# Two heads' Toeplitz rows in one transfer, the last convolution in two groups, and head splits on GpSimd

**Profiler page.** One profiled execution on the slowest core, in us unless ns is written; L12 is line 12 of the kernel. 1 busy time (PEld: TensorE's weight loads), 2 busy tenths in 40 slices (PEclk: granted clock), 3 DMA queues, 4 the chain that ended last, 5 costly groups with the idle time before them and its releaser, 6 DMA issues.

```text
span 176.7 us, 3755 instructions; the slowest of 8 cores (173.8 to 176.7 us)
## 1 busy us (share of the span) xinstructions
PE 166.4 (94%) x1261; PEld 151.2 (86%) x1262; DVE 128.0 (72%) x256; ACT 110.4 (63%) x228; POOL 5.8 (3%) x30
## 2 busy tenths in 40 slices
PE   6768998999999999999999999999999999999980
PEld 1223498999999999999999999999999999998770
DVE  3789676878999997963699966696666677104584
ACT  3549455688599999977484775516654856315172
POOL 3540000000000000000000000000000000000000
PEclk9999999999999999999999999999999999999999
DMA  2572819999965557787299999635730000000003
GB/s 27 127 301 66 213 22 278 273 314 319 361 208 182 178 184 237 267 267 271 69 313 284 269 336 344 244 98 221 265 127 0 4 0 0 0 0 2 4 0 119
DMA packets 6372, 30.00 MB, mean 170 GB/s; under 512 B 1362, under 2 KB 1618, under 8 KB 4690
## 3 DMA queue, kind: packets, MB, share of 16 engines
q1 hardware_dynamic: 5922, 27.67, 49.4%
q10 hardware_dynamic: 432, 2.10, 3.4%
HBM read 29.22 MB, written 0.54 MB: 169 GB/s over the span
## 4 chain that ended last, share of the span: by engine, by line
PE 68%; DMA 11%; DVE 8%; issue 5%; ACT 4%; SPq 1%; DVEq 0%; ACTq 0%
PE bank L395 23%; PE bank L397 23%; PE bank L396 23%; DMA w_raw<-w 5%; DMA t_raw<-kern 4%; DVE w_raw L862 2%; DVE w_low L871 1%; DMA kern<-k_f 1%; SPq L313 1%; DMA par_sb<-par 1%; ACT w_raw L620 1%; DVE exp_f L821 1%; ACT y_b L799 1%; ACT v_f L793 0%; DVE exp_mag_f L821 0%
## 5 line engine op out<-in xcount | busy, mean ns | idle before, releaser
L871 DVE TENSOR_TENSOR w_low<-w_raw,w_high 128x512 fp32r<-128x512 f32 (+3 forms) x53 | 58.4, 1115 | 12.5 <-ACT w_high L637 12.2
L637 ACT ACTIVATE w_high<-w_raw 128x512 fp32r<-128x512 f32 (+3 forms) x53 | 50.0, 967 | 5.0 <-DVE w_raw L862 3.1
L395 PE MATMUL bank<-y_hi,w_high 128*128 128x256 f32 x112 | 31.7, 283 | 0.6 <-DVE y_lo L1015 0.5
L397 PE MATMUL bank<-y_hi,w_low 128*128 128x256 f32 x112 | 31.5, 281 | 0.0
L396 PE MATMUL bank<-y_lo,w_high 128*128 128x256 f32 x112 | 31.5, 281 | 0.0
L395 PE MATMUL bank<-a_hi,w_high 128*128 128x256 f32 x104 | 29.3, 281 | 0.0
L397 PE MATMUL bank<-a_hi,w_low 128*128 128x256 f32 x104 | 29.2, 281 | 0.0
L396 PE MATMUL bank<-a_lo,w_high 128*128 128x256 f32 x104 | 29.2, 280 | 0.0
L698 ACT ACTIVATE h_hi<-act_f 128x256 fp32r<-128x256 f32 x25 | 10.3, 412 | 21.2 <-DVE act_f L1045 21.2
L395 PEld LDWEIGHTS bank<-y_hi,w_high 128*128 128x128 f32 x112 | 21.1, 189 | 1.0 <-issue 1.0
L397 PE MATMUL bank<-h_hi,w_low 128*128 128x256 f32 x78 | 21.9, 281 | 0.0
(11 more groups left out here) (176 smaller groups left out, 288.3 us busy)
## 6 DMA issues: line engine op xcount, KB each, us to landing
w_raw<-w SPq DMA_DIRECT2D x11, 1152.0 KB, 7.8
w_raw<-w SPq DMA_DIRECT2D x12, 768.0 KB, 8.6
w_raw<-w ACTq DMA_DIRECT2D x2, 768.0 KB, 10.8
t_raw<-kern SPq DMA_DIRECT2D x4, 256.0 KB, 5.5
w_raw<-wa SPq DMA_DIRECT2D x1, 1024.0 KB, 6.2
w_t<-wq SPq DMA_DIRECT2D x1, 1024.0 KB, 14.7
x_r<-x_rev ACTq DMA_DIRECT2D x1, 512.0 KB, 6.3
x_n<-x_nat SPq DMA_DIRECT2D x1, 512.0 KB, 17.0
```

The source lines that it names most:

```text
L395: pe.matmul(out_ap, st_hi, mv_hi, start=start, stop=False, skip_group_check=True)
L397: return pe.matmul(out_ap, st_lo, mv_hi, start=False, stop=stop, skip_group_check=True)
L637: act.activation(high(n, cols), raw(n, cols), ACT.Copy).then_inc(w_hi_done[part], 1)
L871: dve.tensor_tensor(low(n, cols), raw(n, cols), high(n, cols).bitcast(F32), ALU.subtract).then_inc(w_lo_done[part], 1)
```

**Timings so far.**

- time, median of 3 runs: 179.98 us (178.04 to 180.1)
- the profiled execution, its own time: 178.44 us
- its span, slowest core: 176.7 us (all cores 173.8 to 176.7)
- TensorE matmul busy: 166.4 us, 94% of the span
- VectorE busy: 128.0 us, 72%
- ScalarE busy: 110.4 us, 63%
- GpSimd busy: 5.8 us, 3%
- granted TensorE clock, mean of each core: 0.994 to 1.0

**Reference program.**

```python
# x: [64 batch, 32 heads, 512]
# layer 0, condition: a causal convolution with a kernel K built from 64 complex states per head
P = dtA[:, :, None] * jnp.arange(length)
K = 2.0 * jnp.einsum('hn,hnl->hl', Ct, jnp.exp(P)).real
y = irfft(rfft(u, n=2*L) * rfft(K, n=2*L)) [..., :L] + u * D[:, None]
y = y * (arange(L) < length)          # per batch entry
# layer 0, FFN: silu(y @ w1.T) * (y @ w3.T) @ w2.T, block-scaled weights, 512 -> 1792 -> 512; x += result
# layer 1: a second gated FFN (512 -> 1376 -> 512) with low-rank terms, then a ternary linear layer with gelu
```

**Change tried.** Heads 1 and 2 are read with one transfer whose rows run through both, gap included (639 + 512 elements, 4604 B); heads 0 and 3 keep their own. The last head's convolution is accumulated in two banks, output blocks 0 and 1 first, then 2 and 3. The eight filler matmuls ahead of chunk 0 are left out. Chunk 0 takes blocks 0 and 1 for gate and up, then blocks 2 and 3. GpSimd subtracts `y_lo` for heads 0 to 2 in place of VectorE. `r_f` gets another place in SBUF.

```diff
-TOEPLITZ = [(h, slice(0, L)) for h in range(HPC)]
+TOGETHER = [(0, 1), (1, 3), (3, 4)]
+T_AT = [0, L, L + KROW, 2 * L + KROW]
+LOWER, UPPER = slice(0, KB // 2), slice(KB // 2, KB)
...
+    LAST_SUMS = [bank[5], bank[6]]
...
-            for i, (h, at) in enumerate(TOEPLITZ):
-                sp.dma_start(t_raw[:, h, at], bass.AP(tensor=kern.tensor, offset=h * KROW + at.start,
-                                                      ap=[[COPIES, P // COPIES], [HPC * KROW + 1, COPIES], [1, at.stop - at.start]])).then_inc(in_t[i], 16)
+            for i, (first, end) in enumerate(TOGETHER):
+                run = (end - first - 1) * KROW + L
+                shifted_rows = bass.AP(tensor=kern.tensor, offset=first * KROW, ap=[[COPIES, P // COPIES], [HPC * KROW + 1, COPIES], [1, run]])
+                sp.dma_start(t_raw[:, T_AT[first]:T_AT[first] + run], shifted_rows).then_inc(in_t[i], 16)
...
+            for h in range(HPC - 1):                                    # GpSimd
+                y, y_high, y_low = (by_head(t[:])[:, :, h] for t in (y_f, y_hi, y_lo))
+                pool.wait_ge(y_high_done, h + 1)
+                pool.tensor_tensor(y_low, y, y_high.bitcast(F32), ALU.subtract).then_inc(y_low_done, 1)
...
+            for ks, place in zip((LOWER, UPPER), LAST_SUMS):            # TensorE, the last head
+                for lag_part, ready, xs in ((lag_high, t_high, (a_hi4, a_lo4)), (lag_low, t_low, (a_hi4,))):
+                    pe.wait_ge(ready, HPC)
+                    for d in range(ks.stop):
+                        at = max(d, ks.start)
+                        for x in xs:
+                            last = pe.matmul(place[:, ...], lag_part(HPC - 1, d), x[:, at - d:ks.stop - d, HPC - 1], ...)
+                last.then_inc(last_sums_done, 1)
...
+            def first_gate_up():
+                pe.wait_ge(y_low_done, HPC - 1)
+                for i, ks in enumerate((range(KB)[LOWER], range(KB)[UPPER])):
+                    pe.wait_ge(y_split, i + 1)
+                    for w in range(2):
+                        for k in ks:
+                            at = block(w * KB + k)
+                            last = mm3(gu_bank(0, w), high(0, at), low(0, at), y_hi[:, k], y_lo[:, k], w == 0 and k == 0, k == KB - 1)
...
-            keep_busy(IDLE, BUSY_MASK)
...
+            def mask_last(i, ks):                                       # VectorE
+                y, y_high, y_low = (by_head(t[:])[:, ks, HPC - 1] for t in (y_f, y_hi, y_lo))
+                sums = LAST_SUMS[i][:, 0:KB // 2 * BATCH].rearrange("p (k b) -> p k b", b=BATCH)
+                dve.wait_ge(last_sums_done, i + 1)
+                step(dve.tensor_tensor(y, sums, cmask[:, ks], ALU.mult))
+                after(step(dve.tensor_tensor(y_high, sums, cmask[:, ks], ALU.mult)))
+                dve.tensor_tensor(y_low, y, y_high.bitcast(F32), ALU.subtract).then_inc(y_split, 1)
...
-            dve.wait_ge(y_high_done, 1)
-            mask_low(0)
             mask(2)
-            dve.wait_ge(y_high_done, 2)
-            mask_low(1)
-            dve.wait_ge(y_high_done, 3)
-            mask_low(2)
...
+            mask_last(0, LOWER)
+            mask_last(1, UPPER)
```

More of the change, by code:

```diff
@@ L77 @@
 BUSY_RATES, BUSY_H, BUSY_THETA, BUSY_TABLES = 6, 6, 5, 4
-BUSY_WRITE, BUSY_READ, BUSY_MASK = 11, 22, 8
+BUSY_WRITE, BUSY_READ = 11, 22
+LOWER, UPPER = slice(0, KB // 2), slice(KB // 2, KB)
 C_LAGM = 0
@@ L184, in build @@
     with ExitStack() as early:
-        t_raw = early.enter_context(nc.sbuf_tensor("t_raw", [P, HPC, L], F32))
+        t_raw = early.enter_context(nc.sbuf_tensor("t_raw", [P, T_AT[-1] + L], F32))
     with ExitStack() as early:
-        t_lo = early.enter_context(nc.sbuf_tensor("t_lo", [P, HPC, L], F32R))
+        t_lo = early.enter_context(nc.sbuf_tensor("t_lo", [P, T_AT[-1] + L], F32R))
         t_hi = early.enter_context(nc.sbuf_tensor("t_hi", [P, HPC, L], F32R))
@@ L192, in build @@
     w_q = sb("w_q", [P, KB, L], BF16)
+    r_f = sb("r_f", [P, 2, RB, TOK])
     idx_i, idx_f = sb("idx_i", [P, BATCH], I32), sb("idx_f", [P, BATCH])
     lmask = sb("lmask", [P, RB, BATCH])
-    r_f = sb("r_f", [P, 2, RB, TOK])
     r_hi = sb("r_hi", [P, 2, RB, TOK], F32R)
@@ L220, in build @@
     in_w = [sem(f"in_w{i}") for i in range(RING)]
-    in_t = [sem(f"in_t{i}") for i in range(len(TOEPLITZ))]
+    in_t = [sem(f"in_t{i}") for i in range(len(TOGETHER))]
     kern_zero, kern_in, out_done = sem("kern_zero"), sem("kern_in"), sem("out_done")
@@ L226, in build @@
         "consts_set", "lag0_zero", "ones_set", "lag0_ready", "den_ready", "h_ready", "versed_ready", "coef_parts", "rates_ready", "turns_ready", "small_sines", "theta_linear", "theta_ready", "trig_ready"))
-    tables_ready, pk_done, kf_ready, xr_hi, xr_lo, t_high, t_low, conv_done, masked, y_high_done, y_split = (sem(n) for n in (
-        "tables_ready", "pk_done", "kf_ready", "xr_hi", "xr_lo", "t_high", "t_low", "conv_done", "masked", "y_high_done", "y_split"))
+    tables_ready, pk_done, kf_ready, xr_hi, xr_lo, t_high, t_low, conv_done, last_sums_done, masked, y_high_done, y_low_done, y_split = (sem(n) for n in (
+        "tables_ready", "pk_done", "kf_ready", "xr_hi", "xr_lo", "t_high", "t_low", "conv_done", "last_sums_done", "masked", "y_high_done", "y_low_done", "y_split"))
     w_scaled, w_half_scaled, w_dn_scaled, w_used = sem("w_scaled"), sem("w_half_scaled"), sem("w_dn_scaled"), sem("w_used")
@@ L284, in down_parts, with lag_high, lag_low @@
         return range(c + 2 - (c == TWO_AHEAD), min(c + 3, SLOT_A))
+    def lag_high(h, d):
+        return t_hi[:, h, block(d)]
+    def lag_low(h, d):
+        return t_lo[:, T_AT[h] + d * P:T_AT[h] + (d + 1) * P]
     def by_head(t):
@@ L311, in _ @@
             sp.wait_ge(kern_in, 16)
-            for i, (h, at) in enumerate(TOEPLITZ):
-                sp.dma_start(t_raw[:, h, at], bass.AP(tensor=kern.tensor, offset=h * KROW + at.start,
-                                                      ap=[[COPIES, P // COPIES], [HPC * KROW + 1, COPIES], [1, at.stop - at.start]])).then_inc(in_t[i], 16)
-            for i in range(len(TOEPLITZ)):
+            for i, (first, end) in enumerate(TOGETHER):
+                run = (end - first - 1) * KROW + L
+                shifted_rows = bass.AP(tensor=kern.tensor, offset=first * KROW, ap=[[COPIES, P // COPIES], [HPC * KROW + 1, COPIES], [1, run]])
+                sp.dma_start(t_raw[:, T_AT[first]:T_AT[first] + run], shifted_rows).then_inc(in_t[i], 16)
+            for i in range(len(TOGETHER)):
                 sp.wait_ge(in_t[i], 16)
@@ L431, in _ @@
             pe.wait_ge(xr_lo, 1)
-            arrivals = {(h, at.start): i + 1 for i, (h, at) in enumerate(TOEPLITZ)}
-            for h in range(HPC):
+            for h in range(HPC - 1):
                 sums = CONV[h][:, 0:KB * BATCH].rearrange("p (k b) -> p k b", b=BATCH)
[L436 to L440, removed]
+                pe.wait_ge(t_high, h + 1)
@@ L442, in _ @@
                 for d in range(KB):
-                    lag_block(d, t_hi, a_hi4, t_high)
-                    lag_block(d, t_hi, a_lo4, t_high)
+                    pe.matmul(sums[:, d:KB], lag_high(h, d), a_hi4[:, 0:KB - d, h], start=d == 0, stop=False, skip_group_check=True)
+                    pe.matmul(sums[:, d:KB], lag_high(h, d), a_lo4[:, 0:KB - d, h], start=False, stop=False, skip_group_check=True)
+                pe.wait_ge(t_low, h + 1)
                 for d in range(KB):
-                    last = lag_block(d, t_lo, a_hi4, t_low, d == KB - 1)
+                    last = pe.matmul(sums[:, d:KB], lag_low(h, d), a_hi4[:, 0:KB - d, h], start=False, stop=d == KB - 1, skip_group_check=True)
@@ L447, in _ @@
                 last.then_inc(conv_done, 1)
-            def gate_up(n, c, mv_hi, mv_lo, halves=None):
+            for ks, place in zip((LOWER, UPPER), LAST_SUMS):
[4 more added lines that the diff above has]
+                        for x in xs:
+                            last = pe.matmul(place[:, (at - ks.start) * BATCH:(ks.stop - ks.start) * BATCH].rearrange("p (k b) -> p k b", b=BATCH),
+                                             lag_part(HPC - 1, d), x[:, at - d:ks.stop - d, HPC - 1],
+                                             start=(d == 0 and x is a_hi4 and ready is t_high),
+                                             stop=(d == ks.stop - 1 and ready is t_low), skip_group_check=True)
+                last.then_inc(last_sums_done, 1)
@@ L451, in gate_up @@
+            def gate_up(n, c, mv_hi, mv_lo):
                 for w in range(2):
@@ L454, in gate_up @@
                     for k in range(KB):
-                        if halves is not None and w == 0 and k % (KB // 2) == 0:
-                            pe.wait_ge(halves, k // (KB // 2) + 1)
                         at = block(w * KB + k)
@@ L459, in gate_up @@
                                    w == 0 and k == 0, k == KB - 1)
+                return last
+            def first_gate_up():
```

(21 more changed lines are left out.)

**Outcome.** Change in run time: +0.7%.

| | before | changed |
|---|---|---|
| time, median of 20 runs each | 178.8 us | 179.8 us |
| ratio of the changed kernel to the one before, 95% interval | | 1.007 (1.0047 to 1.0093) |
| profiled execution, spans of the cores | 173.8 to 176.7 us | 176.0 to 177.6 us |
| mean of the eight spans | 175.47 us | 176.90 us |

What follows compares the result with a forecast made beforehand. The matrix engine was taken as the limit from chunk 0's start. Gains of 0.2 + 0.4 = 0.6 us took 179.98 us to 179.4 us, leaned to 179.2 us for the lowest run; range 177.3 to 180.5 us.

Steps and rivals of the forecast that it cites:

- only what comes before chunk 0: From chunk 0's start at 28.43 us the matrix engine is the limit, so only time brought forward before it can gain.
- 0.2 us kept of an earlier chunk 0: Before 47.44 us: of chunk 0's 0.7 us earlier start, the matrix engine keeps about 0.2 us.
- 0.4 us from rows that land earlier: Toeplitz rows' transfers: one issue of 0.60 us goes, but queues are busy and 508 B more move, so 0.4 us gained.
- the eight filler matmuls as 1.19 us: Ahead of chunk 0: eight filler matmuls of 1.19 us leave the matrix engine.
- Chunk 0 was to start 0.7 us earlier: Start of the first gate and up projections: estimated 0.7 us earlier, near 27.7 us.
- The six matmuls more: Ahead of chunk 0: six more matmuls at about 0.12 us each cost 0.7 us in all.
- VectorE's masks do overlap: Last head's convolution: low sums are ready six matmuls after its rows, so VectorE masks them while the other twelve run.
- the strongest way to a slower kernel: GpSimd's splits before chunk 0: several times VectorE's 0.42 us each, chunk 0 some 2 us late, about 182 us.
- an early chunk 0 would meet late weights: Up to 47.44 us: an early matrix engine meets the same weights, so most of the 0.7 us is not kept.

**Why the prediction was wrong.**

It forecast 179.2 us: 0.6 us less than the 179.98 us then known as the time before, and a little less again because of the lowest run. Measured over 20 runs each, the kernel went from 178.8 to 179.8 us, a ratio of 1.007 (1.0047 to 1.0093). The step that failed is its premise that only what comes before chunk 0 (the first gate and up projections) can change the time. The sum held two gains there, 0.2 us kept of an earlier chunk 0 and 0.4 us from rows that land earlier, and put the end of the program and the clock at nothing. The end of the program cost 0.66 us, more than both gains together, and chunk 0 did not start earlier.

**The main cause is the end of the program.** The joint transfer takes one issue and one wait out of SyncE's program, which becomes 81 instructions long in place of 83. With that, an instruction fetch of 8,192 B that used to fall near 130 us, where SyncE has over 40 us to wait, falls at about 175 us, while the second of the two outputs is under way. That output is issued 0.22 us later after the last VectorE addition and takes 0.42 us longer to land, so that the time from this addition to the end is 3.14 us in place of 2.48 us on average, and longer on every core. Two waits put back on SyncE, on semaphores long set, moved the fetch back, gave 2.55 us and brought the ratio from 1.007 to 1.0016 (0.9980 to 1.0051). Two waits taken out of the kernel before, with nothing else changed, gave 3.13 us and made the eight cores' spans 0.56 us longer on average (standard error 0.09 us). That the length of SyncE's program does it is shown so. Why SyncE issues late, and whether the output's packets wait behind the fetch's, is not shown.

The Trainium skill, in "Runtime: NRT & Kernel Launch", section "Instruction fetch mechanics", says that sequencers fetch their programs in blocks over a DMA queue of their own and that crossing a block boundary is mostly hidden. The trace agrees for the fetch near 130 us, in a wait of over 40 us; the crossing is not hidden at the end, where the tail is 0.66 us longer with it.

**A second cause, in part argued, is the clock.** The prediction counted the eight filler matmuls as 1.19 us that leave the matrix engine. They ran while it waited for VectorE anyway: in the changed kernel, putting them back delays chunk 0 by 0.37 us. Without them the engine runs the last head's narrow matmuls, idles 0.5 us and begins chunk 0, and on some cores it then gets half its clock (1.2 of 2.4 GHz) for 3.41 us; the core that did so in the profile took 10.07 us from chunk 0 to the first down projection in place of about 8.6 us. In the profiles of the changed kernel and of the one with the SyncE waits added, the clock fell within 0.4 us of chunk 0's start on 3 of 16 cores; in four profiles of kernels with the fillers it fell there on none of 32. Why only some cores lose it is not shown, as all of them idle 0.5 us. A mean clock of 0.990 or less was found in 27 of 152 core executions of the changed kernel, against 10 of 384 of the kernel before, and in 3 of 80 with the fillers alone put back; nearly every execution (17 of 19) of the changed kernel had such a core, and in 11 of 19 it was the slowest. What this adds to the time is not separated: with the fillers alone put back the ratio was 1.0027 (0.9992 to 1.0062), whose interval overlaps that of the changed kernel, and with the SyncE waits put back but the low clocks left it was 1.0016 already.

**Chunk 0 was to start 0.7 us earlier.** Counted from the first Toeplitz issue it started 0.37 us later on average (12.49 against 12.12 us). With the SyncE waits added it was 12.30 us, with two waits taken out of the kernel before 12.44 us, so it was not earlier, and that it was later is not firm. The six matmuls more were sized right (0.65 us, 0.7 us forecast), and VectorE's masks do overlap; but since the fillers had run in a wait, what was gained after the last convolution's start is only 0.17 us (2.67 against 2.84 us from there to chunk 0). Head 1, which now lands with head 2, began its convolution 7.10 us after the first issue in place of 6.53 us; in three other profiles with the joint transfer it was 6.59 to 6.76 us, and with two waits taken out of the kernel before 6.59 us, so this is not firm either.

**The rows were to land 0.4 us earlier.** The weight loads, which wait for the rows, were issued 7.23 us after the first Toeplitz issue in the changed profile, 7.62 us when the joint transfer was the only change, and 7.70 us in the kernel before; with two waits taken out of the kernel before it was 8.11 us. That leans the forecast way, but the interval varies by 2 us among the cores of one execution, and nothing of it reached chunk 0. No firm gain.

**GpSimd was named as the strongest way to a slower kernel,** at several times VectorE's 0.42 us. It takes 0.73 us for most splits (at most 1.12 us), and the matrix engine does wait for it last, but only 0.5 us; with the splits back on VectorE chunk 0 began no sooner after the convolution (0.50 to 0.78 us on seven cores), and the ratio was 1.0131 (1.0083 to 1.0179), with low clocks in 14 of 32. The side was right, the mechanism wrong.

**That an early chunk 0 would meet late weights,** and so keep only 0.2 us, was not tested, as chunk 0 was never early. It was read from one wait of 0.20 us of the matrix engine, which in the profile of the kernel before stands on the slowest core alone; the other seven have none there.

With the fillers and the SyncE waits both put back, the rest of the change (joint transfer, split convolution, block pairs, GpSimd splits) came to 1.0011 (0.9971 to 1.0050), with spans 0.03 us shorter on average (standard error 0.12 us): neither gain nor loss that can be seen.

**What to carry to other kernels.**

Taking an instruction out of a queue's program can move that queue's later instruction fetches, so compare the tails of the two traces, and the times of the instruction queue's packets, before the stage that was edited is blamed; here two waits on set semaphores moved the fetch back. Filler matmuls in a wait are not free to remove: look at the granted clock of the stage behind them, on all cores and over many executions, since one core in six can be enough to set the time of the slowest of eight. A single profile of each kernel is not enough either: the two profiled here differ by 1.43 us in the mean of their spans, where all executions differ by some 0.6 us. And a stretch of the waits that ends last (GpSimd's here) is not yet what it costs: the engine had been free for 0.5 us only.

**What was not expected of the hardware.**

A fetch of 8,192 B, 0.31 to 0.76 us on its DMA engine, that falls among the last outputs goes with an end that is 0.66 us longer on average, where the fetch near 130 us, in a wait of over 40 us, shows no cost. A mean clock of 0.990 or less came on a part of the cores and of the executions only: 3% of the core executions before, 18% without the fillers, and 44%, in four executions, with VectorE's splits back as well; in the profiles the granted clock falls to half for 3.41 us at a time. And identical code up to the first Toeplitz issue took between 15.5 and 17.5 us on the cores of one execution, with the landing of one small write.
